# The first six row tiles' terms on VectorE, a new order of loads, and a ninth tile of x

### What does this kernel compute?

```python
def _layernorm(x, axis=-1, eps=1e-5):
    m = jnp.mean(x, axis=axis, keepdims=True)
    v = jnp.var(x, axis=axis, keepdims=True)
    return (x - m) / jnp.sqrt(v + eps)

# x: (2, 4096, 4096) f32; w1, w2, W: (4096, 4096)
xn = _layernorm(x)
attn = jnp.einsum('ds,td->st', w1, w2) * sparse_mask
y = jax.nn.gelu(jnp.einsum('bds,st->bdt', xn, attn) + b2, approximate=False)
f = jnp.einsum('bsh,oh->bso', xn, W * mask)
out = x + y + f
```

### What was edited?

VectorE adds the two terms of y (`term_y`) and the term of F (`term_w`) of tiles 0 to 5, where ScalarE prepared them and GpSimd added them before. The loads of x tiles 6 and 7 stand behind pieces of W, and a ninth place takes tile 8 during the F loop; its statistics move ahead of the loop's end. Tile 0 of x is loaded in two halves.

```diff
-XS = 8
+XS = 9
...
-        xi = E(nc.sbuf_tensor("xi", [128, 2 * D], BF16))
+        xi = E(nc.sbuf_tensor("xi", [128, 3 * D], BF16))
...
-        ta = E(nc.sbuf_tensor("ta", [128, 2 * TS], F32))
...
         def xt(j):
 
             s = j % XS
+            if s == 8:
+                return xi[:, 2 * D:3 * D]
...
-                t.wait_ge(x_ld[i % XS], x_count(i))
+                if i == 0:
+                    t.wait_ge(x_half, 16)
+                else:
+                    t.wait_ge(x_ld[i % XS], x_count(i))
                 for c in range(SC):
+                    if i == 0 and c == SC // 2:
+                        t.wait_ge(x_ld[0], 16)
...
+            def term_y(i):
+
+                v.wait_ge(y_raw, i + 1)
+                if i == 0:
+                    v.wait_ge(small_ev, 1)
+                    v.wait_ge(c_ld[0], 16)
+                v.scalar_tensor_tensor(ybs(i), csA[:, :], sti(i, NEGM), ybs(i),
+                                       ALU.mult, ALU.add).then_inc(ye_op, 1)
+                v.wait_ge(ye_op, 2 * i + 1)
+                v.scalar_tensor_tensor(ybs(i), b2B[:, :], sti(i, SD), ybs(i),
+                                       ALU.mult, ALU.add).then_inc(ye_op, 1)
+
+            def term_w(i):
+
+                if i == 0:
+                    v.wait_ge(sumw_ev, 1)
+                v.wait_ge(f_ev, i + 1)
+                v.scalar_tensor_tensor(auxs(i), csW[:, :], sti(i, NMR), auxs(i),
+                                       ALU.mult, ALU.add).then_inc(we_op, 1)
...
             group_second(0)
+            for i in range(4):
+                term_y(i)
             statistics(6)
             statistics(7)
             group_first(1)
+            statistics(8)
             group_second(1)
+            term_y(4)
+            term_y(5)
             for i in range(EARLY):
                 f_evacuate(i)
+            for i in range(EARLY):
+                term_w(i)
             y_evacuate(6)
-            statistics(8)
+            statistics(9)
             f_evacuate(6)
             y_evacuate(7)
-            statistics(9)
+            statistics(10)
             f_evacuate(7)
-            statistics(10)
             statistics(11)
             group_first(2)
...
             def gelu(i):
                 if i < EARLY:
-                    s.wait_ge(u_op, i + 1)
+                    s.wait_ge(ye_op, 2 * (i + 1))
...
+            root(0)
             square(6)
-            root(0)
-            prepare(0)
-            prepare(1)
+            for i in range(4):
+                gelu(i)
             square(7)
+            square(8)
             root(1)
-            column_sums_w()
-            prepare_w(0)
-            prepare_w(1)
-            gelu(0)
-            gelu(1)
-            prepare(2)
-            prepare(3)
-            prepare_w(2)
-            prepare_w(3)
-            gelu(2)
-            gelu(3)
-            prepare(4)
-            prepare(5)
-            square(8)
-            prepare_w(4)
-            prepare_w(5)
             gelu(4)
             gelu(5)
+            column_sums_w()
             prepare(6)
+            prepare(7)
+            square(9)
             gelu(6)
-            square(9)
-            prepare(7)
+            square(10)
             gelu(7)
-            square(10)
             square(11)
             square(12)
...
+                if j == 0:
+                    g_.dma_start(out=xt(0)[:, 0:2048], in_=x_in[0, :, 0:2048]).then_inc(x_half, 16)
+                    g_.dma_start(out=xt(0)[:, 2048:D], in_=x_in[0, :, 2048:D]).then_inc(x_ld[0], 16)
+                else:
+                    g_.dma_start(out=xt(j), in_=x_in[j, :, :]).then_inc(x_ld[j % XS], 16)
...
-            for j in range(1, XS):
+            for j in range(1, 6):
                 x_load(j)
             w_load(0)
             w_load(1)
...
                 mask(q)
                 if q + 3 < NQ:
                     w_load(q + 3)
-            for i in range(4):
-                bias(i)
-            for j in range(8, 8 + EARLY):
+                if q == 0:
+                    x_load(6)
+                elif q == 2:
+                    x_load(7)
+                elif q == 4:
+                    x_load(8)
+            for j in range(XS, XS + EARLY):
                 x_load(j)
-            for i in range(4):
-                add_w(i)
-                add_gelu(i)
-            bias(4)
-            bias(5)
-            for i in (4, 5):
-                add_w(i)
+            for i in range(EARLY):
                 add_gelu(i)
             for i in (6, 7):
                 bias(i)
                 add_w(i)
                 add_gelu(i)
-                x_load(i + 8)
+                x_load(i + XS)
...
-                if i + 8 < RC:
-                    x_load(i + 8)
+                if i + XS < RC:
+                    x_load(i + XS)
```

More of the change, by code:

```diff
@@ L88, in build_program @@
         sm_ld = [sem(f"sm_ld{i}") for i in range(6)]
+        x_half = sem("x_half")
         x_ld = [sem(f"x_ld{i}") for i in range(XS)]
@@ L109, in build_program @@
         st_set = sem("st_set")
+        ye_op = sem("ye_op")
+        we_op = sem("we_op")
         y_ev = sem("y_ev")
@@ L118, in build_program @@
         sd_set = sem("sd_set")
-        prep_a = sem("prep_a")
         prep_b = sem("prep_b")
@@ L124, in build_program @@
         w_mask = sem("w_mask")
-        u_a = sem("u_a")
         u_op = sem("u_op")
@@ L345, in x_sums @@
                 v.wait_ge(x_ld[j % XS], x_count(j))
+                if j == 0:
+                    v.wait_ge(x_half, 16)
                 sums(xt(j), S[:, (j % 4) * 128:(j % 4 + 1) * 128], x_sum)
@@ L390, in group_second @@
                 if g >= 3:
-                    v.wait_ge(prep_v, 4 * (g - 2))
-                    v.wait_ge(prep_b, 4 * (g - 2))
+                    if g >= 4:
+                        v.wait_ge(prep_v, 4 * (g - 2) - EARLY)
+                        v.wait_ge(prep_b, 4 * (g - 2) - EARLY)
                     v.wait_ge(gelu_done, 4 * (g - 2))
@@ L413, in y_evacuate @@
                 v.wait_ge(unit_mm, y_unit(i) + 1)
-                v.wait_ge(u_op, i + 1)
+                v.wait_ge(u_op, i - EARLY + 1)
                 v.tensor_tensor(ybs(i), unit_bank(y_unit(i))[:, :], ybs(i),
                                 ALU.add).then_inc(y_ev, 1)
+            def term_y(i):
[14 more added lines that the diff above has]
+                                       ALU.mult, ALU.add).then_inc(we_op, 1)
             def f_evacuate(i):
@@ L479, in square @@
                 if j == 0:
+                    s.wait_ge(x_half, 16)
                     s.wait_ge(a_mm, 32)
@@ L495, in prepare @@
                 s.wait_ge(st_set, i // 4 + 1)
-                if i == 0:
+                s.wait_ge(pre_g, i - 5)
+                if i == EARLY:
                     s.wait_ge(c_ld[0], 16)
[L498 to L507, removed]
+                s.activation(ybs(i), csA[:, :], AF.Identity, scale=sti(i, NEGM))
+                if i >= EARLY + 2:
+                    s.wait_ge(u_op, i - EARLY - 1)
                 s.activation(two(tb, i), b2B[:, :], AF.Identity,
                              scale=sti(i, SD)).then_inc(prep_b, 1)
[L510 to L517, removed]
+                if i >= EARLY + 2:
+                    s.wait_ge(pre_v, i - EARLY - 1)
                 s.activation(two(tv, i), csW[:, :], AF.Identity,
@@ L621, in x_load @@
                     g_.wait_ge(x_sq, j - XS + 1)
-                elif j >= 4:
+                elif 4 <= j < 8:
                     g_.wait_ge(a_mm, 32)
-                elif j >= 2:
+                elif 2 <= j < 4:
                     released(52 + 2 * j)
                     released(53 + 2 * j)
-                g_.dma_start(out=xt(j), in_=x_in[j, :, :]).then_inc(x_ld[j % XS], 16)
+                if j == 0:
+                    g_.dma_start(out=xt(0)[:, 0:2048], in_=x_in[0, :, 0:2048]).then_inc(x_half, 16)
+                    g_.dma_start(out=xt(0)[:, 2048:D], in_=x_in[0, :, 2048:D]).then_inc(x_ld[0], 16)
+                else:
+                    g_.dma_start(out=xt(j), in_=x_in[j, :, :]).then_inc(x_ld[j % XS], 16)
             def w_load(q):
@@ L648, in bias @@
             def bias(i):
[L649 to L654, removed]
+                g_.wait_ge(prep_b, i - EARLY + 1)
                 g_.tensor_tensor(ybs(i), ybs(i), two(tb, i), ALU.add).then_inc(u_op, 1)
             def add_w(i):
[L658 to L662, removed]
+                g_.wait_ge(xr_ld[i % 6], 16 * (i // 6 + 1))
+                g_.wait_ge(prep_v, i - EARLY + 1)
                 g_.tensor_tensor(auxs(i), auxs(i), two(tv, i), ALU.add).then_inc(pre_v, 1)
@@ L666, in add_gelu @@
                 g_.wait_ge(gelu_done, i + 1)
-                g_.wait_ge(pre_v, i + 1)
+                if i < EARLY:
+                    g_.wait_ge(we_op, i + 1)
+                else:
+                    g_.wait_ge(pre_v, i - EARLY + 1)
                 g_.tensor_tensor(auxs(i), auxs(i), ybs(i), ALU.add).then_inc(pre_g, 1)
```

### What does the profiler show before the change?

How to read it: one execution, slowest core, us unless ns; L and a number is a source line. 1 busy time by engine, 2 the same in 40 slices (tenths; PEclk the granted TensorE clock), 3 DMA queues, 4 the chain that set the end, 5 groups by cost and what they waited for, 6 DMA issues and landing times.

```text
span 1222.0 us, 14265 instructions; the slowest of 8 cores (1218.6 to 1222.0 us)
## 1 busy us (share of the span) xinstructions
PE 1129.3 (92%) x5067; PEld 569.6 (47%) x5170; DVE 760.7 (62%) x540; ACT 442.7 (36%) x374; POOL 361.7 (30%) x363
## 2 busy tenths in 40 slices
PE   4779999999699909998999999999999999999998
PEld 1324444445355404554555555555555555555554
DVE  0002222129981577888979797877869797887840
ACT  0000000015324425374544536364554536364531
POOL 2101111120586403151432314041422314151422
PEclk9889999999899959998999999999999999999999
DMA  8999999999854963755738374563728374654100
GB/s 133 183 180 199 186 186 189 181 180 169 204 140 64 178 154 69 156 101 106 147 69 173 72 161 79 129 113 94 147 61 172 70 164 77 139 106 101 43 18 27
DMA packets 45430, 156.47 MB, mean 128 GB/s; under 512 B 5296, under 2 KB 5296, under 8 KB 37168
## 3 DMA queue, kind: packets, MB, share of 16 engines
q0 software_dynamic: 22032, 113.29, 54.4%
q1 hardware_dynamic: 23328, 42.26, 10.7%
HBM read 245.74 MB, written 16.78 MB: 215 GB/s over the span
## 4 chain that ended last, share of the span: by engine, by line
PE 65%; DMA 14%; DVE 12%; issue 4%; POOL 3%; ACT 2%; DVEq 0%; POOLq 0%; ACTq 0%; SPq 0%
PE ps L233 27%; PE ps L226 27%; PE ps L280 10%; DVE S L337 9%; DMA w1r<-w_in 8%; DMA out_t<-aux 3%; DMA xi<-x_in 2%; DMA aux<-xres_in 1%; ACT w1r L483 1%; POOL aux L668 1%; PE ps L306 1%; DVE Tq L363 1%; DVE R L365 1%; POOL yb L655 1%; PE ps L265 0%
## 5 line engine op out<-in xcount | busy, mean ns | idle before, releaser
L337 DVE TENSOR_REDUCE S<-w1r 128x128 f32<-128x4096 f32 x80 | 351.2, 4409 | 2.2 <-ACT w1r L483 2.2
L226 PE MATMUL ps<-Ab,w2T 128*128 128x512 bf16 x1005 | 225.1, 379 | 1.2
L233 PE MATMUL ps<-WmT,w2T 128*128 128x512 bf16 x938 | 210.5, 379 | 0.9
L280 PE MATMUL ps<-w2T,w1r 128*128 128x512 bf16 x815 | 182.0, 381 | 8.2 <-DMA w1r<-w_in 6.7
L226 PEld LDWEIGHTS ps<-Ab,w2T 128*128 128x128 bf16 x1024 | 115.9, 113 | 105.1
L323 DVE TENSOR_TENSOR Ab<-ps,aux 128x512 bf16<-128x512 f32 x32 | 20.1, 684 | 224.8 <-PE ps L280 219.5
L655 POOL TENSOR_TENSOR yb<-yb,tb 128x512 f32<-128x512 f32 x64 | 81.2, 1269 | 262.8 <-ACT tb L508 261.6
L233 PEld LDWEIGHTS ps<-WmT,w2T 128*128 128x128 bf16 x960 | 108.2, 113 | 97.9
L668 POOL TENSOR_TENSOR aux<-aux,yb 128x512 f32<-128x512 f32 x64 | 81.4, 1271 | 238.1 <-ACT yb L526 230.3
L483 ACT ACTIVATE w1r<-w2T 128x4096 f32<-128x4096 bf16 x32 | 115.9, 3623 | 75.0 <-DVE S L337 75.0
L337 DVE TENSOR_REDUCE S<-w2T 128x128 f32<-128x4096 bf16 x32 | 141.2, 4411 | 0.0
(11 more groups left out here) (62 smaller groups left out, 945.7 us busy)
## 6 DMA issues: line engine op xcount, KB each, us to landing
w1r<-w_in POOLq DMA_DIRECT2D x64, 512.0 KB, 23.5
w2T<-x_in POOLq DMA_DIRECT2D x32, 1024.0 KB, 10.8
xi<-x_in POOLq DMA_DIRECT2D x16, 1024.0 KB, 12.0
w1r<-x_in POOLq DMA_DIRECT2D x16, 1024.0 KB, 10.6
aux<-xres_in SPq DMA_DIRECT2D x64, 256.0 KB, 4.0
out_t<-aux SPq DMA_DIRECT2D x64, 256.0 KB, 6.8
aux<-sm_in SPq DMA_DIRECT2D x32, 256.0 KB, 15.7
w2T<-w_in POOLq DMA_DIRECT2D x8, 512.0 KB, 33.1
```

What stands on the lines that cost most here:

```text
L226: m = t.matmul(unit_bank(y_unit(i))[:, :], xc(i, c), Ab32[:, c, :], start=(c == 0), stop=(c == SC - 1))
L233: m = t.matmul(unit_bank(f_unit(i))[:, :], xc(i, c), WmT32[:, c, :], start=(c == 0), stop=(c == SC - 1))
L280: i = t.matmul(ps[(b % 2) * 4 + j][:, :], w1s[:, n % 8, dd, j * 128:(j + 1) * 128], w2T32[:, d, :], start=(d == 0), stop=(d == SC - 1))
L337: v.tensor_reduce(dst, src.rearrange("p (h k l) -> p k h l", h=8, l=4), AX.XY, ALU.add).then_inc(read, 1)
```

### What were the times without the change?

| | |
|---|---|
| time, median of 3 | 1223.29 us (1221.79 to 1225.03) |
| profiled execution: time, span of its slowest core | 1223.58 us, 1222.0 us |
| PE busy | 1129.3 us, 92% |
| DVE busy | 760.7 us, 62% |
| ACT busy | 442.7 us, 36% |
| POOL busy | 361.7 us, 30% |
| PE busy in 410 to 430, 430 to 450, 450 to 470 us | 15.10, 0.00, 11.08 us |
| granted TensorE clock there | 0.98, 0.50, 0.67 |

### Did it help?

Change in run time: -0.41%.

The changed kernel takes 1218.57 us (median of 5 runs, 1216.16 to 1219.36), the kernel before 1222.89 us (1221.79 to 1225.03) beside it: a ratio of 0.9959 with a 95% interval of 0.9945 to 0.9972. It is faster by 4.3 us. Some executions were disturbed on one die; ratios, and the times given for the experiments, are of the others alone.

The account below looks back on a forecast made before the run. TensorE bounds the steady part, but VectorE and transfers set the time between 280 and 460 us. Group 2's product near 444 instead of 459 gives 15 us, a smaller later wait and clock perhaps 3: 1205 us, range 1194 to 1217.

Parts of the forecast that it names:

- the eight terms: VectorE's additions to y before group 1's product in the F loop: priced like six F evictions (4.04 us), some 5.4 us.
- strongest way to a slower kernel: Each of the eight terms waits beside GpSimd's mask multiplication; F loop ends some 30 us later than forecast, time about 1235 us.
- the likeliest case: The eight terms cost 5.4 us, the F loop ends near 377 us, and the kernel takes 1205 us.
- group 2's product: Behind the F loop, after the last residual and one tile's statistics: near 444 us instead of 459, a gain of 15 us.
- a first store 6 us behind the loop's end: GpSimd loses 18 additions, x loads go out at the loop's end; first store near 383 instead of 388.8 us.
- a chain of 44.7 us to the last residual: Store, residual, store, residual behind the loop: length left alone, ending near 428 instead of 433.5 us.
- one tile's statistics instead of two: Tile 8's two reductions, about 9 us, move ahead of the loop's end, leaving one tile's statistics behind the chain.
- the end of the loop: The F loop ends about 5 us later, near 377 us, because of VectorE's eight terms.
- A later wait, for group 4's statistics: A smaller later wait for statistics and less time at the lower clock give perhaps 3 us more.
- The 9.2 us wait for the first masked piece of W: TensorE's wait should vanish as W comes two tiles of x earlier; counted as no gain.

### Why the prediction had the direction right and the size wrong

**The outcome and its main cause.** The forecast was 1205 us, 18 us under the time before, with a range of 1194 to 1217 us; measured were 1218.6 us, 4.3 us under. Most of the gain was given back: of VectorE's eight new additions to y of tiles 0 to 3 (the terms), which stand in the F loop, three waited for GpSimd's mask multiplications of W on the slowest core, so that the eight took 18.05 us and held up everything behind them. With masks of 16 columns instead of 2048 the same kernel took 1203.2 us; with the masks whole and the eight terms moved behind the last of them, so that each took 0.75 us, 1209.1 us.

**The step that failed.** The prediction priced the eight terms at 5.4 us, like the six F evictions of the kernel before (VectorE's additions of an F product to the residual), which took 4.04 us together. Alone the terms do cost about that: 6.1 us with masks of 16 columns. But the evictions had been measured at a time when GpSimd did nothing, and one of their inputs lies in PSUM, where TensorE puts its products; the terms read two tensors in SBUF, the other on-chip memory, and run while GpSimd masks W, 4.1 us a piece. Three of the eight took 5.29, 4.56 and 4.37 us instead of 0.75, and the eight 18.05 us. On the other cores one or two of the eight waited, and the eight took 9.7 to 14.3 us. The prediction had named this as its strongest way to a slower kernel, all eight waiting, and left it out of the likeliest case, though the trace of before already had a four-element operation of VectorE at 4.47 us next to a mask.

The Trainium skill's page "SBUF — State Buffer", section "Who interferes with whom", says that a VectorE instruction with two SBUF inputs contends with a GpSimd instruction that reads SBUF, that the order of issue decides which of the two blocks, and that tensor_reduce on trn2 never contends. This trace agrees on the first and the last: the terms wait, while every reduction takes 4.4 us whether a mask runs or not. On the order it agrees for two of the three waiting terms; the first has a record that begins 0.63 us before the mask's, and it waited all the same.

**The sum, as it came out.** From VectorE's timelines, group 1's product moved from 362.36 to 375.38 us: 0.4 from a later start, 3.2 from the cast in group 0's statistics (3.37 us, it met a mask), 18.05 from the terms, and back 6.0 and 2.6 us from small operations that had met GpSimd's masks (6.0) and its additions of the bias (2.6) before and mostly no longer did; together 13.0. The forecast had only the terms in this sum. The rest come to 5.0 us earlier, so with the terms at their price of 5.4 us the product would have stayed where it was. The remainder of the loop then took 11.7 us instead of 9.95, which makes 14.75 at its end. From there the marks are these (us):

| | before | after | difference |
|---|---|---|---|
| end of the F loop (what waits for it goes on) | 372.31 | 387.06 | +14.75 |
| loop's end to the first store | 16.48 | 10.25 | -6.23 |
| first store to tile 7's F eviction (store, residual, store, residual) | 47.97 | 43.77 | -4.20 |
| that eviction to group 2's product | 22.11 | 13.45 | -8.66 |
| group 2's product | 458.87 | 454.53 | -4.34 |

Of the four differences that add up to the last line, the second to the fourth were foreseen in kind: a first store 6 us behind the loop's end (it was 10.25, as VectorE came to the evictions 3.7 us late, at 390.75), a chain of 44.7 us to the last residual (41.0), and one tile's statistics instead of two (8.66 us, foreseen 9). The first, the end of the loop, was foreseen as 5 us and was 14.75. With the loop's end 10 us later than forecast, group 2's product came at 454.5 and not at 444. A later wait, for group 4's statistics, fell from 4.55 to 3.59 us; the forecast had allowed 3 us for it and the clock. The sum is for the slowest core of either execution; by core, group 2's product came 0.9 us (core 7) to 11.1 us (core 1) earlier than on the same core before. How many terms meet a mask wasn't weighed in the forecast: it had none in the likeliest case and all eight in the worst.

**What of the change gains.** The ninth place, which lets tile 8's statistics run before the loop's end: with the terms put back on ScalarE and GpSimd and all else as changed, the kernel took 1215.5 us, and group 2's product came at 450.3 us, 8.6 us earlier than before, the length of the two reductions (8.7 us) that no longer stand ahead of it. In the place that they have, the terms on VectorE are worth nothing or less; behind the masks, where the kernel took 1209.1 us, they are worth some 6 us.

**What was right to leave out.** The 9.2 us wait for the first masked piece of W did go, and nothing came of it, as forecast: 8.2 us of wait for ScalarE's copy of tile 5's y took its place, since that copy stands behind a square that waits for VectorE, and at chunk 24 TensorE waited another 12.2 us for group 1's statistics.

**What wasn't seen.** After the loop TensorE waited 5.3 us for the column sums of W, queued on ScalarE behind two gelus. It cost nothing that could be measured: with the sums put first the kernel took 1217.6 us, inside the spread of the changed kernel (1216.2 to 1219.4), and the wait for group 2's product grew from 6.75 to 15.43 us.

### What carries over to other kernels?

Before work moves to an engine that "has time", look at what the other engines run in the very stretch where it will land: an elementwise operation measured while GpSimd was idle says little of the same operation beside long GpSimd operations. In a timeline, suspect a wait and not work where one instruction of a group takes six times the others and ends just behind another engine's instruction; the same eight terms cost 18 us in the masks' way and 6 us behind them. Look at every core: here the count of waiting terms went from one to three by core, and the slowest sets the time. And a wait of TensorE can be worth nothing when removed if a later wait takes it up, as with the 5.3 us here.

### What did the hardware show beyond that?

- The wait can fall on GpSimd: the last mask multiplication, which began 0.03 us after a term of 0.75 us, took 4.63 us instead of 4.10.
- A VectorE term whose record begins first may still lose: the first one begins at 335.89 us, while GpSimd still issues transfers, and waits for a mask that begins at 336.52 us. Cores 0, 2 and 5 show the same, with 5.29 us for that term and a mask 0.6 us behind its start. Why it didn't get ahead of that mask was not tried.
- Of six VectorE terms of F and six GpSimd additions, each addition depends on the term of its tile and runs beside a later one; the six terms took 8.13 us, 1.36 us each instead of 0.75. An F eviction, with one input in PSUM, took its usual 0.74 us in the middle of such an addition:

```profile
473.32 0.74 DVE L455 SCALAR_TENSOR_TENSOR aux<-ps,stt,aux 128x512 f32<-128x512 f32 x1
...
472.57 1.28 POOL L670 TENSOR_TENSOR aux<-aux,tv 128x512 f32<-128x512 f32 x1
```

- TensorE's 12.2 us wait in the F loop ended at 375.38 us. Its granted clock from 370 to 390 us was 0.80 of full speed in the mean, between its levels of 1.2 and 2.4 GHz, and the rest of the loop took 11.7 us (375.38 to 387.06) instead of 9.95:

```profile
350.00:370.00 20.00, 13.19 (x62) 6.58 (x59) 20.00 (x5) 7.25 (x3) 3.47 (x1) 0.95 0.31 92
370.00:390.00 20.00, 12.09 (x50) 5.68 (x50) 16.69 (x20) 2.80 (x4) 2.68 (x5) 0.80 0.03 4
```

These are windows of the trace after: stretch, its length, busy us (and instructions) of PE, PEld, DVE, ACT and POOL, the granted clock, the share of DMA time and GB/s.
